# The front of an attention kernel in another order: ACT scales the tokens, late weights and part of the values come later, the mask is split two passes on

### What does this kernel compute?

```python
def _L0_xattn_ref(x, kv, wq, wk, wv, wo, bo, gq, gkv):     # kv = ctx_1024, no mask
    xn = rmsnorm(x, gq)                                    # rmsnorm: x * rsqrt(mean(x*x) + 1e-6) * w
    kvn = rmsnorm(kv, gkv)
    q = (xn @ wq.T).reshape(B, S, 16, 16)
    k = (kvn @ wk.T).reshape(B, K, 16, 16)
    v = (kvn @ wv.T).reshape(B, K, 16, 16)
    attn = softmax(einsum('bshd,bkhd->bhsk', q, k) * 16 ** -0.5)
    o = einsum('bhsk,bkhd->bshd', attn, v).reshape(B, S, 256)
    return xn + o @ wo.T + bo

def _L1_xattn_ref(x, xa, mask, ...):                       # xa = ctx_1024
    h = layernorm(x, attn_ln_w, attn_ln_b)
    x = x + mha(h, h, ..., mask=mask)                      # self attention, 512 x 512 with the mask
    h = layernorm(x, cross_ln_w, cross_ln_b)
    x = x + mha(h, xa, ..., mask=None)                     # cross attention, 512 x 1601
    h = layernorm(x, mlp_ln_w, mlp_ln_b)
    return x + (gelu_exact(h @ fc1_w.T + fc1_b) @ fc2_w.T + fc2_b)
```

### What was edited?

In the list of slots, the transposition of x comes before the first bound; the order of turn, total, key and query0 is another; five values (0 to 4) have slots of their own behind the keys, four (5 to 8) go with every second of the eight slots of pass 0's maxima, one with the second of two slots behind them, and three with the first three steps of pass 0 (before: eight, three and two). The scaling of the normed tokens (start_hat) goes from DVE to ACT. The context's 128-row tiles of one piece are loaded with four neighbouring rows on a partition. The late weights, rows and columns are loaded in four batches during the first slots and passes, where before all were issued ahead of the first store. The memsets of ones come at the start. The mask's loads go from pass 1, step 0 to pass 3, step 0, its split from pass 1, step 2 to pass 3, step 2; CROSS bound and total go from pass 1, steps 2 and 4, to pass 2, steps 1 and 3. LEAD goes from 2 to 3: maxima of a pass run one step later in the passes ahead of it, in the first and the third stage.

```diff
...
@@ -235,43 +240,54 @@
             taken = upto
         some[-1][0].max_end = one
 
-    t_groups = [list(range(i, min(i + 4, KVT))) for i in range(0, KVT, 4)]
-
-
-    gap(Job("bound", L0))
-    gap(Job("xturn", L0, 0))
-    for c in range(DC):
-        gap(Job("turn", L0, c=c, ts=t_groups[0]))
-    gap(Job("total", L0))
-    gap(Job("query0", L0, 0))
-    for i, chunk in enumerate(L0.chunks):
-        if i + 1 < len(t_groups):
-            turns = [gap(Job("turn", L0, c=c, ts=t_groups[i + 1])) for c in range(DC)]
-            if i == 1:
-                turns[1].loads.append(("queries", 0))
-            if i == 2:
-                turns[1].loads.append(("keys", L0, 0, 0))
-        gap(Job("key", L0, o=0, chunk=chunk))
-    last = [gap(Job("key", L0, o=1, chunk=chunk)) for chunk in L0.chunks]
-    last[0].loads.append(("keys", L0, 0, 1))
-    last[2].norm_x = last[3].hat_x = True
+    gap(Job("xturn", L0, 0)).hats.append(PX[0])
+    gap(Job("bound", L0)).hats.append(1)
+
+    def turn(i):
+        return [gap(Job("turn", L0, c=c, ts=T_GROUPS[i])) for c in range(DC)]
+
+    def key(o, i):
+        return gap(Job("key", L0, o=o, chunk=L0.chunks[i]))
+
+    turn(0)
+    gap(Job("total", L0)).hats.append(2)
+    turn(1)
+    key(0, 0)
+    gap(Job("query0", L0, 0)).hats.append(3)
+    key(0, 1)
+    turn(2)[0].loads.append(("queries", 0))
+    key(0, 2).hats.append(4)
+    turn(3)[0].loads.append(("keys", L0, 0, 0))
+    key(0, 3)
+    key(1, 0).norm_x = True
+    key(1, 1).loads.append(("keys", L0, 0, 1))
+    key(1, 2)
+    key(1, 3)
     values = [Job("value", L0, ts=[t]) for t in range(KVT)]
-    first = [gap(values[i]) for i in range(8)]
-    maxima(PASSES[0], first)
-    first[1].set_ones = True
-    gap(smalls=[Job("max", of=PASSES[0])]).loads += [("queries", 1), ("keys", L0, 1, 0)]
-    soon = [gap(value) for value in values[8:11]]
+    for one in values[0:5]:
+        gap(one)
+    slots[-1].loads += [("queries", 1), ("keys", L0, 1, 0)]
+    slots[-1].hats.append(PX[1])
+    maxima(PASSES[0], [gap(values[5 + i // 2]) if i % 2 else gap() for i in range(8)])
+    gap(smalls=[Job("max", of=PASSES[0])]).loads += [("row", 0), ("row", 1), ("late", 0, 8)]
+    soon = [gap(), gap(values[9])]
 
 
     steps(PASSES[0:8])
-    for i in (0, 1):
-        at[0, i].fills.append(values[11 + i])
+    at[0, 0].start_x = True
+    at[1, 0].bounds = True
+    at[2, 0].bias = True
+    for i in (0, 1, 2):
+        at[0, i].fills.append(values[10 + i])
+    at[0, 5].loads.append(("late", 8, 16))
+    at[1, 1].loads.append(("late", 16, 24))
+    near(0, 9).loads.append(("late", 24, 99))
     near(0, 3).fills.append(Job("xturn", L0, 1))
     near(0, 5).fills.append(Job("query0", L0, 1))
-    near(0, 7).loads += [("queries", 2), ("queries", 3)]
-    near(0, 9).smalls.append(Job("bound", CROSS))
-    near(0, 11).smalls.append(Job("total", CROSS))
-    LEAD, SHARE = 2, (5, 5, 5, 5, 5, 5, 2)
+    near(0, 8).loads += [("queries", 2), ("queries", 3)]
+    near(1, 1).smalls.append(Job("bound", CROSS))
+    near(1, 3).smalls.append(Job("total", CROSS))
+    LEAD, SHARE = 3, (5, 5, 5, 5, 5, 5, 2)
 
     def lead(n):
 
...
@@ -690,7 +704,7 @@
                         h = PX.index(i)
                         sp.dma_start(x_res[:, h], a["x"][h * HQ:(h + 1) * HQ, :].rearrange("(t p) d -> p t d", p=P)).then_inc(piece_loaded[i], 16)
                     elif L0.rows[ts[-1]] == P:
-                        sp.dma_start(c_tok[:, ts[0]:ts[-1] + 1, :], a["ctx"][ts[0] * P:(ts[-1] + 1) * P, :].rearrange("(t p) d -> p t d", p=P)).then_inc(piece_loaded[i], 16)
+                        sp.dma_start(c_tok[:, ts[0]:ts[-1] + 1, :], a["ctx"][ts[0] * P:(ts[-1] + 1) * P, :].rearrange("(p t) d -> p t d", p=P)).then_inc(piece_loaded[i], 16)
                     else:
                         sp.dma_start(c_tok[0:L0.rows[ts[0]], ts[0], :], a["ctx"][ts[0] * P:KV, :]).then_inc(piece_loaded[i], 16)
 
@@ -804,20 +818,22 @@
                     sp.dma_start(dst, max_rows[0:NPART * MAX_ROWS, :]).then_inc(job.loaded_at[0], 16)
 
                 load_piece(0)
-                for one in early[:4]:
-                    load_constant(*one, first_loaded[one])
+                load_constant(*early[0], first_loaded[early[0]])
+                load_constant(*early[1], first_loaded[early[1]])
                 for i in range(1, len(pieces) - 1):
                     load_piece(i)
-                for one in early[4:]:
-                    load_constant(*one, first_loaded[one])
+                load_constant(*early[4], first_loaded[early[4]])
                 load_piece(len(pieces) - 1)
                 sp.wait_ge(key_ones, 1)
                 for e in range(NPAR):
                     src = c_one[0:2, :].unsqueeze(1).broadcast_to([2, NB, KV])
                     sp.dma_start(keys_l0[e * PW + KP:e * PW + KM, :, :], src).then_inc(l0_ones, 16)
-                for one in late:
-                    load_constant(*one, w_late)
-                sp.dma_start(fc1_b[:, :], a["L1_xattn_fc1_b_col"]).then_inc(w_late, 16)
+
+                def load_late(i0, i1):
+                    for one in late[i0:i1]:
+                        load_constant(*one, w_late)
+                    if i1 == 99:
+                        sp.dma_start(fc1_b[:, :], a["L1_xattn_fc1_b_col"]).then_inc(w_late, 16)
 
                 deferred = []
                 for n, slot in enumerate(slots):
@@ -836,9 +852,14 @@
                             load_keys(*which)
                         elif what == "queries":
                             load_queries(UNITS[which[0]], *which[1:])
+                        elif what == "late":
+                            load_late(*which)
+                        elif what == "row":
+                            one = early[5 + which[0]]
+                            load_constant(*one, first_loaded[one])
                         else:
                             set_ones(what)
-                    if slot.step and slot.step[0].n == 1 and slot.step[1] == 0:
+                    if slot.step and slot.step[0].n == 3 and slot.step[1] == 0:
 
                         sp.wait_ge(*jobs["value", L0, None][-1].use.full)
                         sp.wait_ge(l0_ones, 16 * NPAR)
@@ -874,22 +895,20 @@
                                             pattern=[[-1, P]], channel_multiplier=1).then_inc(ident_made, 1)
                 pool.wait_ge(consts_set, 3)
 
-                def set_ones():
-
-                    for v in (values_ctx, values_self):
-                        nc.gpsimd.memset(v[:, :, :, :, DH:VH], 1.0).then_inc(consts_set, 1)
+                for v in (values_ctx, values_self):
+                    nc.gpsimd.memset(v[:, :, :, :, DH:VH], 1.0).then_inc(consts_set, 1)
 
                 def square(n):
                     nc.gpsimd.tensor_tensor(w_sq[n], w[n], w[n], ALU.mult).then_inc(squared, 1)
 
                 def first_bounds():
 
+                    for n in BOUND_OF[:2]:
+                        pool.wait_ge(first_loaded["w", n], 16)
+                        square(n)
                     for i, n in enumerate(("L0_xattn_gkv", "L0_xattn_gq")):
                         pool.wait_ge(first_loaded["col", n], 16)
                         nc.gpsimd.tensor_tensor(bound_vec[:, i, :], col[n], col[n], ALU.mult).then_inc(vec_made, 1)
-                    for n in BOUND_OF[:2]:
-                        pool.wait_ge(first_loaded["w", n], 16)
-                        square(n)
 
                 def cross_bounds():
 
...
@@ -984,7 +1003,7 @@
                                 dst = values_ctx[0:r, :, t, :, 0:DH]
                                 last = nc.gpsimd.tensor_tensor(dst, dst, by_head(row["L1_xattn_cv_b"][0:r]), ALU.add)
                             last.then_inc(biased.sem, 1)
-                    if slot.step and slot.step[0].n == 1 and slot.step[1] == 2:
+                    if slot.step and slot.step[0].n == 3 and slot.step[1] == 2:
 
                         pool.wait_ge(masks_loaded, 32)
                         for i in range(NCP):
@@ -1025,13 +1044,6 @@
                     dve.wait_ge(*step_at[i][2])
                     nc.vector.scalar_tensor_tensor(out=spread[:, 1, t0:t1], in0=spread[:, 0, t0:t1], scalar=EPS_RMS, in1=mean_var[:, t0:t1, 1],
                                                    op0=ALU.add, op1=ALU.add).then_inc(norm_step.sem, 1)
-
-                def start_hat(i):
-                    dve.wait_ge(*rstd_at[i])
-                    for t in pieces[i]:
-                        src, r = tile_src[t]
-                        last = nc.vector.tensor_scalar(src, src, rstd[0:r, t:t + 1], None, ALU.mult)
-                    last.then_inc(piece_hat.sem, 1)
 
                 def last_parts(job):
                     cw = job.width
@@ -1253,27 +1265,21 @@
                         tail_hat(job)
 
                 start_norm(0)
-                start_hat(0)
                 start_norm(1)
                 take_bound(the("bound", L0))
-                start_hat(1)
```

(42 more changed lines are left out.)

### Where does the old version spend its time?

How to read it: one execution, slowest core, us unless ns; L and a number is a source line. 1 busy time by engine, 2 the same in 40 slices (tenths; PEclk the granted TensorE clock), 3 DMA queues, 4 the chain that set the end, 5 groups by cost and what they waited for, 6 DMA issues and landing times. The chain is left out here.

```text
span 632.1 us, 11313 instructions; the slowest of 8 cores (619.5 to 632.1 us)
## 1 busy us (share of the span) xinstructions
PE 533.4 (84%) x4124; PEld 239.5 (38%) x4124; DVE 406.2 (64%) x976; ACT 362.5 (57%) x636; POOL 105.5 (17%) x108
## 2 busy tenths in 40 slices
PE   2758899960999998997678897889989999998888
PEld 2523333430333333435544453313333333333277
DVE  3655666840698896223389996699658998972040
ACT  1320125850599797783217776605558897985922
POOL 5240000048000001003325554400100000001010
PEclk9995557985599899899899998956668997997999
DMA  7947060140020000141611322321010000000000
GB/s 213 194 95 111 2 91 2 38 139 0 1 107 2 2 1 2 53 114 44 123 29 51 62 41 45 63 67 67 1 43 1 2 2 1 3 1 1 1 9 25
DMA packets 31113, 29.22 MB, mean 46 GB/s; under 512 B 5056, under 2 KB 28081, under 8 KB 31057
## 3 DMA queue, kind: packets, MB, share of 16 engines
q1 hardware_dynamic: 31061, 28.52, 19.7%
HBM read 21.71 MB, written 6.42 MB: 45 GB/s over the span
## 5 line engine op out<-in xcount | busy, mean ns | idle before, releaser
L1334 ACT ACTIVATE probs<-psum,score_scale 128x512 f32<-128x512 f32 (+1 forms) x416 | 253.2, 693 | 98.6 <-PE psum L1503 96.9
L1133 DVE TENSOR_REDUCE part_max<-psum 128x1 f32<-128x401 f32 (+1 forms) x512 | 257.9, 564 | 57.3 <-PE psum L1549 56.2
L1580 PE MATMUL psum<-probs,values_ctx 128*17 128x256 f32 (+1 forms) x1664 | 144.3, 423 | 4.2 <-ACT o_sum L1368 3.1
L1549 PE MATMUL psum<-keys_l,queries 48*128 48x401 f16 (+1 forms) x256 | 79.9, 402 | 34.2 <-DVE part_max L1133 24.6
L1549 PE MATMUL psum<-keys_cross,queries 48*128 48x401 f16 (+1 forms) x256 | 82.9, 392 | 5.1 <-DVE part_max L1133 3.3
L1503 PE MATMUL psum<-queries,keys_cross 50*128 50x256 f16 (+1 forms) x416 | 55.9, 299 | 6.5 <-ACT probs L1334 3.8
L1549 PEld LDWEIGHTS psum<-keys_l,queries 48*128 48x128 f16 x256 | 21.4, 100 | 97.6 <-DVE part_max L1133 60.2
L1503 PE MATMUL psum<-queries,keys_l 50*128 50x256 f16 (+1 forms) x416 | 54.8, 297 | 2.5 <-DVE neg_rows L1196 1.8
L967 POOL TENSOR_TENSOR t_rstd<-t_spread,neg_half 128x2 f32<-128x2 f32 x6 | 4.2, 701 | 293.0 <-DVE t_spread L1224 293.0
L1432 ACT ACTIVATE values_ctx<-psum 128x256 f32<-128x256 f32 (+1 forms) x26 | 10.0, 385 | 74.1 <-PE psum L1636 74.1
L1580 PEld LDWEIGHTS psum<-probs,values_ctx 128*17 128x17 f32 (+1 forms) x1664 | 28.8, 98 | 56.9 <-issue 52.2
(11 more groups left out here) (153 smaller groups left out, 575.0 us busy)
## 6 DMA issues: line engine op xcount, KB each, us to landing
keys_cross<-k_parts_cross SPq DMA_DIRECT2D x12, 200.1 KB, 4.7
masks<-in_L_xattn_fc_w SPq DMA_DIRECT2D x2, 1024.0 KB, 6.2
keys_cross<-in_ctx_T SPq DMA_DIRECT2D x2, 800.5 KB, 6.4
probs<-in_ctx SPq DMA_DIRECT2D x3, 512.0 KB, 9.6
queries<-q_parts_self SPq DMA_DIRECT2D x24, 64.0 KB, 2.5
keys_self<-k_parts_self SPq DMA_DIRECT2D x12, 128.0 KB, 5.0
k_parts_L<-mask_parts SPq DMA_DIRECT2D x6, 200.5 KB, 5.8
k_parts_cross<-keys_self SPq DMA_DIRECT2D x6, 200.5 KB, 2.8
```

The lines of the kernel that those rows point to most:

```text
L1133: op = nc.vector.tensor_reduce(dst, bank(use)[:, 0:cw], AX.X, ALU.max)
L1334: nc.scalar.activation(weights_of(c), bank(use)[0:r], ACT.Exp, scale=score_scale[0:r, SC[one.st]:SC[one.st] + 1]).then_inc(use.read[0], 1)
L1549: nc.tensor.matmul(bank(use)[:, 0:cw], queries_h[e * PW:e * PW + KP, unit.slot, b, qt * P:(qt + 1) * P], keys(st)[e * PW:e * PW + KP, unit ...
L1580: last = nc.tensor.matmul(o_ps[32 * j:32 * j + VH, part * HQ:(part + 1) * HQ], values(st)[0:r, unit.g, t, one.head(j), :], probs[0:r, of.n ...
```

### How fast was the old version?

| | before |
|---|---|
| time, median of 3 runs | 626.97 us (626.7 to 634.58) |
| time of the profiled execution | 633.72 us |
| its span on the profiled (slowest) core | 632.1 us |
| spans of the other seven cores | 619.5 to 623.3 us |
| mean granted TensorE clock, 8 cores | 0.846 to 0.868 |

### What was expected?

PE was taken to bound the first stage's steps, ahead of which it waits for keys and works at the lower clock. Gains of 20.5 (wait), 7 (clock) and 10.5 us (front) summed to 38, so 589 us, range 575 to 604.

### What happened to the run time?

New time over old: 0.949, so faster.

The changed kernel takes 599.35 us in the median (592.96 to 616.38 in 5 runs); before it was 626.97 us. The ratio is 0.949, with a 95% interval of 0.945 to 0.953: faster by about 5%. In some executions of either kernel the cores of one die show a lower clock than the others and the time is some per cent longer, as in the one of 616.38 us; the ratios here leave them out, so that 0.949 is not the quotient of the two medians (0.956). The profiled execution took 592.96 us; its slowest core spans 591.2 us, the others 580.5 to 590.5 us, at a mean granted clock of 0.887 to 0.915.

The account below looks back on a forecast made before the run.

Parts of the forecast that it names:

- a wait of PE: Pass 1: PE stands 20.57 us while DVE waits for CROSS total's power behind the mask's split on POOL; removing it gives 20.5 us.
- a low clock behind it: Behind PE's wait: granted clock 0.63 in 29 us against 0.93 ahead; 21.30 us of PE would be 14.4, so 7 us.
- the front: Last key projection to first step: 50.5 us becomes 43; with an earlier projection and a costlier step, about 10.5 us gained.
- a short job behind a long one on POOL: Pass 1: CROSS total's power follows the mask's split in POOL's order, coming at 156.01 us; PE stands 20.57 us.
- the split cost nothing where nobody waits for it: Pass 3: POOL's next work after the moved split is a pass or more away, so nobody waits for the split.
- The wait and the clock behind it: Pass 1 and behind it: 20.5 us from PE's wait for total's power, 7 us more from the low clock afterwards.
- the clock that stays low: Warning: a clock that stays low although PE's wait is gone would take some of the 38 us; no size given.
- the value in a step: Front: one of the values moves into a step, and this extra value costs 2 us back.
- the last key projection would end 5 us earlier: Front: scaling on ACT and late weights out of the way bring the last key projection some 5 us forward from 40.5 us.
- the five values: Front: five of eleven values fill PE's 8.07 us wait for the keys, estimated at 10 us for the five.
- The rival of the forecast: Passes 1 and 2: POOL and DVE wait for late weights on SyncE's queue; about 627 us; within 2% had chance 0.04.

### Why was the prediction right, and where its sum was not?

The forecast was 589 us, in a range of 575 to 604, by a sum of three gains: 20.5 us of a wait of PE, 7 us of a low clock behind it, 10.5 us of the front. The kernel took 599.35 us, ratio 0.949 (0.945 to 0.953). The direction and the range held; the middle was 10 us too low.

**The main cause, a short job behind a long one on POOL: right.** In the kernel before, POOL did the power for the third stage's total, 0.58 us of work, behind some 19 us of the mask's split. DVE waited 20.23 us for it on the slowest core, and PE 20.57 us for DVE:

```profile
156.62 0.15 DVE L1066 TENSOR_SCALAR query_up<-query_up 128x1 int32<-128x1 int32 x1 [20.23 <-POOL query_up L913]
```

After the change the power runs 21 us ahead of the split, and pass 1 fell from 41.7 to 16.7 us. With nothing changed in the kernel before but the mask's loads and split, put two passes later, the wait was gone on all eight cores, passes 1 and 2 took 23.0 us less and the ratio was 0.976 (0.968 to 0.984): this is the main cause of the gain, and the front is the other.

**Why the split's place matters: only in part the order.** Two runs put the split and the third stage's two jobs together again, in pass 2. With the split one pass earlier in the changed kernel, pass 2 took 41.8 us in place of 22.2 and the time rose to 615.43 us; with the two jobs a pass later in the kernel before and the split left where it was, pass 2 took 34.9 us in place of 21.6 and the ratio was 0.984 (0.978 to 0.990). In neither was it the long wait over again: DVE waited 4.06 us for total's power in the first and 2.76 us for bound's in the second. The rest is that POOL's operations held DVE's small ones (9.6 us in all a core in the first, 4.3 to 7.4 in the second) and that PE worked at the lower clock (36.2 and 25.6 us of pass 2). The prediction had the order, and had the split cost nothing where nobody waits for it; that step failed, and pass 4 paid for it (below).

**The wait and the clock behind it, 27.5 us: 3 us too much.** Passes 1 and 2 together fell from 63.3 to 38.9 us, by 24.4. The wait of 20.57 us is that of the slowest core, where the prediction read it; on the eight cores it was 14.9 to 20.57 us, 16.2 in the median, and the other 8 us go with the clock, though no run separates the two. Its low level took 41.0 us of these passes before, the wait included, and 3.4 after (medians), but up to 17.1 us of it stays in pass 2, and the cores with over 10 us of it took 25.3 to 27.0 us for that pass in place of 22.1: the clock that stays low, of which the prediction had warned. Putting the two jobs into pass 2 cost nothing on balance: with the split moved alone passes 1 and 2 took 22.4 and 17.9 us, in the changed kernel, with the jobs moved too, 16.7 and 22.2.

**The front, 12.5 us less 2 for the value in a step: too small.** The first exponential came 16.7 us earlier and pass 0 took only 0.4 us more. The step that failed is that the last key projection would end 5 us earlier, since ACT scales the tokens: PE reached the values at 39.80 us where the keys had ended at 40.5 before. The gain came behind it. The 8.07 us wait for the keys went, and the five values took 4.48 us and not 10, since PE, with no wait ahead of them, was still at the upper clock. With the values back among the maxima the first exponential came 6.4 us later, compared on cores with the same clock, and the wait for the keys did not return: the values' place is worth some 6 us, the rest of the front some 10.

**What the sum did not have: POOL holds DVE.** The split no longer keeps anybody waiting by its order, but it now runs beside passes that make maxima. In the changed kernel, PE, DVE and ACT around 170 us:

```profile
168.40 4.07 POOL L1018 TENSOR_TENSOR keys_self<-keys_self,mask_parts 128x2048 f32<-128x2048 f32 x1
168.75 3.74 DVE L1167 SCALAR_TENSOR_TENSOR neg_parts<-neg_max,neg_parts 128x8 f16<-128x8 f32 x1
...
173.03 0.99 PE L1568 MATMUL psum<-keys_l,queries 48*128 48x401 f16 x2 [3.53 <-DVE part_max L1145]
...
175.71 1.26 ACT L1340 ACTIVATE probs<-psum,score_scale 128x512 f32<-128x512 f32 x2 [4.85 <-PE psum L1522]
```

DVE's operation on 8 numbers a partition, 0.16 us as a rule, ends with POOL's (168.75 + 3.74 = 172.49; 168.40 + 4.07 = 172.47). The maxima stop, PE waits 3.53 us, and the clock falls: this core had 10.2 us at the lower level from 171.5 us on. Pass 4 took 25.0 us in place of 19.1, so 5.9 us of the gain were given back. That the split's place does this is shown: with the split alone moved to pass 3 pass 4 rose to 26.8 us, and with the split in pass 2 of the changed kernel it fell to 18.4. The Trainium skill has the rule of the hold in "SBUF — State Buffer", section "SBUF: two separate sides": GpSimd (POOL) and VectorE (DVE) share a pair of ports, and of a GpSimd operation that reads SBUF and a VectorE operation with two inputs there, whichever starts first has the pair for its whole instruction. The trace agrees, with 172.49 against 172.47 us. With the split cut into quarters the longest such operation was 1.01 us, which shows that DVE waits for the one POOL operation that runs. How much of the 5.9 us is the hold's is not shown: pass 4 took 21.2 us in the cut kernel (20.2 to 22.8) and 22.2 us in a second trace of the uncut one (21.1 to 25.5), and the cut kernel's time, 601.89 us, could not be told from the uncut kernel's.

**Where the other 10 us are.** On the median core of the profiled pair the gain was 37.3 us, against 38 forecast. That is luck twice over. The misses above cancel: 3 us too much for the wait and the clock and 5.9 us for pass 4, against 6 us too little for the front and 3.7 us behind pass 4 that nobody forecast and that did not come again. And the pair flatters the change: the profiled execution of the kernel before took 633.72 us, where the median is 626.97, and that of the changed kernel, with 592.96 us, was the quickest of five. In three others, of 598.27 to 601.70 us, the median core took 588.2 to 592.6 us and not 584.9. Between a second trace of the changed kernel and one of the kernel before, on two chips, the median core gained 32.8 us and the slowest 24.2; passes 1 and 2 gained 21.8 there, pass 4 lost 4.3, and the rest behind pass 4 gained nothing.

The executions and cores of the changed kernel differ along with the clock they are granted. Over seven executions of it on one chip the spans of its cores went from 576.9 to 606.9 us, closely with the mean granted clock of each (correlation of the 56 pairs of span and clock: -0.96). A part of it is a clock of 0.81 of the full one. In the second trace of the changed kernel two cores had it for 112 to 116 us of the first 189; their passes 1 and 3 took 18.3 us in place of 16.7, it put them back by some 8 us up to the end of pass 3, and one of them set the time (601.1 us, where the slowest core without it took 594.3). In two traces of the kernel before, 16 cores, 0.81 did not occur; in five traces of kernels with the new front it was on 22 of 40 cores, on 20 of them in the first 200 us; in two of kernels with the old front and a split or jobs moved, on 4 of 16, on 2 of them in the first 200 us. So the forecast took the gain of one core at the clocks of one trace for the gain of the metric. That the new front brings 0.81 on fits these counts, and on the one chip that ran both the kernel before and three kernels with the new front it was 0 of 8 cores against 18 of 24 in the first 200 us; but it is one execution of each, and no run isolates the cause, which stays open.

The rival of the forecast, that the late weights would come too late for POOL and DVE, didn't happen: POOL waited 23.83 us for them in a stretch in which the trace shows nobody waiting for POOL.

### What carries over to other kernels?

Look at each engine's queue for a short job on which others wait and which stands behind a long one that nobody needs yet: POOL was busy for only 17% of the span here, and only the chain of waits (PE on DVE on POOL) shows it. Then look at what would run beside the long job in its new place, by each engine's own durations: GpSimd's long operations can hold a VectorE operation on a few numbers to their end, and that hold shows as a long instruction and not as a wait. Moving the long job out of passes 1 and 2 took 23.0 us from them, moving the two waiting jobs later took 10.8; but it gave 7.7 us back in pass 4, and the ratios of the two kernels (0.976 and 0.984) have intervals that overlap. Cutting the long job into pieces shortens the hold (from 3.74 to 1.01 us), though the time did not show it here. A gain read from one core's trace is the metric's gain only if the other cores keep the same clock; compare the medians and the slowest of the cores in more than one execution.

### What did the runs show of the hardware?

- A third granted clock, 0.81, between the levels of 1.2 and 2.4 GHz (0.50 and 1.00), for tens of microseconds at a time. The traces have it on pairs of cores (0 and 1, 2 and 3, 4 and 5, 6 and 7) and never on one alone: in the second trace of the changed kernel only on 4 and 5 of their die. The Trainium skill, in "TensorE: Matmul & The Clock Gate", section "Seeing it yourself", names a peak-current limiter that holds a whole die at 13/16 (81.2%) of the clock. The figure agrees; that it takes the whole die does not, as 6 and 7 had none of it in that trace.
- GpSimd's long operations held some of VectorE's small ones and not others. Held to the end of GpSimd's operation were SCALAR_TENSOR_TENSOR and TENSOR_SCALAR on neg_parts (up to 3.75 us in place of 0.16), TENSOR_SCALAR on 128x2 int32 (5.11 us in place of 0.17) and a TENSOR_TENSOR of 128x2 (1.72 us in place of 0.16), all from SBUF to SBUF. Not held were the reductions from PSUM, with their usual 0.56 us, and the reduction neg_max from SBUF to SBUF, 128x8 from 128x32: 0.17 to 0.19 us in all 56 cases beside the split in seven traces.
